# Half of the last batch's down products behind the experts, second sum closed at expert 26, last logits first

## The chip, the cores and the metric

The kernel runs on one core of a Trainium2 chip. The metric is the device time of one execution in microseconds, the median of several runs. The engines are PE (TensorE), DVE (VectorE), ACT (ScalarE), POOL (GpSimd) and SP (SyncE, which here only starts DMAs). The DMAs that SP starts run on hardware queue q1, those that POOL starts on software queue q0; both use the same 16 DMA engines.

## The reference

For four batches of 512 tokens with 512 channels, a bidirectional recurrence (decay scans forward and backward) gives `flat`. On `flat` runs a mixture of experts and a shared expert, and x is added:

```
logits = flat @ gate_w.T; scores = sigmoid(logits)
topk_idx, topk_w = route_tokens(scores, bias_corr)      # 4 of 32 experts, grouped
xe = zeros(E, 256, D).at[e_flat, pos].set(flat[tok], mode='drop')
ye = relu2(xe @ up_w.T) @ down_w.T                      # per expert, H = 256
routed = sum over the 4 choices of topk_w * ye[expert, pos]
shared = relu2(flat @ shared_up_w.T) @ shared_down_w.T  # HS = 1024
out = x + routed + shared
```

`pos` is a token's place in its expert's list (at most 256 rows per expert). relu2(x) is the square of max(x, 0).

## The kernel before

Every matmul product is split into three (`three`, lines 352 to 356): high by high, high by low, low by high part, accumulated in one PSUM bank. The program has three stages.

**Batches.** ACT and DVE compute `flat` in 16 tiles of 128 channels, four to a batch. For each batch b PE turns the rows (`turn_tile`), makes the logits (12 matmuls, `turn_rows`), turns them (`turn_logits`), and computes the shared expert in eight blocks: `up(b, j)` is 12 matmuls into one of the two ring banks 4 and 5, ACT squares it and DVE makes the low part (`h_low`), and `down(b, j)` adds 3 matmuls to each of the four banks 0 to 3 (`acc`), one per 128 tokens. After block 7 ACT copies the banks into `y` (`sum_out`) and POOL adds them to `out` (`add_shared`, four DMAs of 256 KB). In between DVE chooses the experts (`choose`, ending in the mask), PE makes the positions from the mask (`positions`), DVE turns them into slot numbers (`slots`), and POOL sends the token rows into `slot_rows` by 16 indirect DMAs (`send`). In the last batch `choose` has the low parts of blocks 0 and 1 within it.

**Experts.** SP loads an expert's 256 slots and weights (four buffers, `raw` and `xe`). In step e PE turns expert e+1's rows (`turn_expert`, banks 6 and 7), does `expert_up` of e (24 matmuls of 256 columns) and `expert_down` of e-1 (12 of 512 columns, banks 0 and 1). ACT scales the result into `y` (`results`, two tiles per expert, buffers of even and odd experts apart), and POOL scatters it with add by two indirect DMAs (`add_result`, line 1160). Even experts go to `half_sum`, odd ones to `out`; a scatter waits for the one two experts before. The last even expert, 30, goes to `out` and waits for 29; 31 waits for 30. Expert 31's result also waits on ACT until 29's scatter has left `y`.

**Merge.** SP loads `half_sum` in four DMAs of 1 MB, one per batch, into `raw` (line 347), once 28's scatter has landed and the weights in that buffer are split. POOL waits for all scatters and adds the four to `out` (line 1170); the kernel ends when these have landed.

The order on each engine is that of the code, written by hand; `s_` names are semaphores.

Of the kernel before, what the change touches and what calls it, by code (L numbers as in the profile page):

```python
# [33 lines left out]
NZ = E * CAP * ROW // (P * ZW * ZREP)  # L34
ZHALF = 2
EXP_KLIM = 10686474581524.463
RAW = 4


def adaln_moe_kernel(nc, xT, kT, xrow, cond, wdec, ubon, gateT, bias, upT, downT, supT, sdownT, out):  # L40
# [4 lines left out]
    with ctx:  # L45
# [149 lines left out]
        s_half, s_whole = [sem(f"s_half_sum_loaded{n}") for n in range(B)], sem("s_half_sum_added")  # L195
        s_zhalf = sem("s_half_sum_zeroed")

        NT = B * NC
# [44 lines left out]
        def chunk(parts_, q):  # L243

            up, dn = parts_
            return up[:, q, :] if q < NC else dn[:, 2 * (q - NC):2 * (q - NC) + 2, :].rearrange("p j c -> p (j c)")

        def half_of(b):
# [34 lines left out]
        def _(sp):  # L283
# [58 lines left out]

            sp.wait_ge(s_sc[0], 32 * (E // 2 - 1))
            for b in range(B):
# [6 lines left out]
        def _(pe):  # L351
# [14 lines left out]
            def first_batch():  # L366


                for c in range(NC):
# [8 lines left out]
                    for j in range(EARLY):  # L378
                        ins = three(acc[j][:, :], [w[:, c, j * P:(j + 1) * P] for w in sup], flat, c == 0, c == NC - 1)
                        if c == NC - 1:  # L380
                            ins.then_inc(s_early, 1)

            def turn_rows(b):

                pe.wait_ge(s_flat, NC * (b + 1))
                for i in (0, 1):
                    turn_tile(b, i)
                pe.wait_ge(s_flo, NC * (b + 1))
                pe.wait_ge(s_pint, b)
                for c in range(NC):  # L390
                    ins = three(misc[0:E, :], [gate_hi[:, c, :], gate_lo[:, c, :]],
                                [x[b % 2][:, c, :] for x in (flat_hi, flat_lo)], c == 0, c == NC - 1)
                ins.then_inc(s_lg, 1)
                for i in (2, 3):
                    turn_tile(b, i)
# [81 lines left out]
            def expert_down(e, u):  # L477
                pe.wait_ge(s_ehl, e + 1)
                pe.wait_ge(s_dnl, e + 1)
                w = expert_weights(u, True)  # L480
                for h in range(NS):
                    if isinstance(e, int) and e == 0:
                        pe.wait_ge(s_accf, NI * B)
                    wait(pe, s_y, 2 * (e - 1) + h + 1)
                    for hb in range(NH):
                        ins = three(ybank[h][:, :], [x[:, u % 2, hb * CAP + h * P:hb * CAP + (h + 1) * P] for x in (hh, hl)],
                                    [x[:, hb, :] for x in w], hb == 0, hb == NH - 1)
                    ins.then_inc(s_yd, 1)

            for b in range(B - 1):  # L490
# [10 lines left out]
                for j in range(NJ):  # L501
# [8 lines left out]
                    down(b, j)  # L510
                    if j == 2:
                        positions(b)

            turn_rows(B - 1)
# [19 lines left out]

            turns(pe, step)

        @block.scalar
        def _(act):
# [61 lines left out]
            def post(J):  # L600
# [13 lines left out]
                act.activation(hq[:, J % 2, :], relu, ACT.Square).then_inc(s_sq, 1)  # L614
                act.wait_ge(s_sq, J + 1)
                if J >= 3:
                    last = J - 3
                    if last % NJ == NJ - 1:
                        act.wait_ge(s_acc, NI * (last // NJ + 1))
                    else:  # L620
                        act.wait_ge(s_dn, last - last // NJ + 1)
                act.activation(hh[:, J % 3, :], hq[:, J % 2, :], ACT.Copy).then_inc(s_hh, 1)  # L622

            def sum_out(b):

                if b < B - 1:
                    act.wait_ge(s_lgt, b + 2)
                for i in range(NI):
# [93 lines left out]
            for n in range(NT + 1):  # L722
# [23 lines left out]
                if s >= 1 and c == 0:  # L746
                    if s == 1:
                        early_blocks()
                    else:
                        rows_out(s - 1, (0, 1))  # L750
                    logits_out(s - 1)
                    if s > 1:
                        rows_out(s - 1, (2, 3))
                post_at(n, 2)
# [4 lines left out]
            for j in range(NJ):  # L759
# [23 lines left out]
        def _(dve):  # L783
# [99 lines left out]
            def h_low(J):  # L883
                dve.wait_ge(s_hh, J + 1)
                dve.tensor_tensor(hl[:, J % 3, :], hq[:, J % 2, :], hh[:, J % 3, :].bitcast(FP),  # L885
                                  ALU.subtract).then_inc(s_hl, 1)
# [161 lines left out]
            def split_h(e, u):  # L1048
                dve.wait_ge(s_esq, e + 1)
                if isinstance(e, int) and e == 0:  # L1050
                    dve.wait_ge(s_acc, NI * B)
                if not (isinstance(e, int) and e < 2):
# [5 lines left out]
            def xt_low(e, i, u):  # L1058
# [4 lines left out]
                if isinstance(e, int) and e == 1:  # L1063
                    dve.wait_ge(s_acc, NI * B)
                link(dve.tensor_copy(wx[:, u, :][:, :, None], xe[:, u, :, bass.ds(e + C, 1)].bitcast(FP)))
# [16 lines left out]

            turns(dve, step)


        @block.gpsimd
        def _(pl):
# [47 lines left out]
            for b in range(B):  # L1135
# [4 lines left out]
                send(b)  # L1140
            add_shared(B - 1)

            def add_result(e):
# [4 lines left out]
                elif e == 1:  # L1148
                    for i in range(NI):
                        pl.wait_ge(s_added[i], 16 * B)  # L1150
# [21 lines left out]
            pl.wait_ge(s_whole, 16 * B)  # L1172

# [33 lines left out]
```

## Time and profile before

| | us |
|---|---|
| median of 3 runs | 562.75 (562.39 to 564.19) |
| the profiled execution | 561.77 |
| its span in the trace | 560.0 |
| PE busy | 422.5 |
| DVE busy | 394.2 |
| ACT busy | 347.7 |
| POOL busy | 218.0 |

The span begins at the first record and ends at the last; 1.77 us of the time lie outside it. Start times below count from the span's start.

### The profile page before, as it was taken

Reading aid. Unit: us, or ns where it says so; the run is one execution under the profiler, and the core shown is the slowest. Engines: PE = TensorE matmul, PEld = TensorE weight load, DVE = VectorE, ACT = ScalarE, POOL = GpSimd, SP = SyncE. Lnnn points to the kernel's source line nnn. Section 1 sums busy time; section 2 is a strip of 40 time slices with the busy share of each in tenths; the row PEclk is TensorE's granted clock in tenths of the full one; section 3 lists DMA queues with packets and bytes.
Section 4 is the critical chain, followed back from the end, with each engine's and each line's share of the span. In section 5 each row is a group of like instructions: output and inputs, shape, how many; then the busy total and the mean of one; then the engine's idle time right before and its main releaser. Section 6 shows DMA issues by size and latency. Waiting matters only on the chain. (4 is left out here: it accounts for less than half of the span.)

```text
span 560.0 us, 7879 instructions
## 1 busy us (share of the span) xinstructions
PE 422.5 (75%) x2365; PEld 352.6 (63%) x2365; DVE 394.2 (70%) x738; ACT 347.7 (62%) x528; POOL 218.0 (39%) x164
## 2 busy tenths in 40 slices
PE   0043792877789797989998999999999999995000
PEld 0022572655566565767887989999999999994000
DVE  5999689999899969994513677777777677771000
ACT  5655483765567484553544688888888888883000
POOL 1000000038501852057474175566655666553330
PEclk9997796997999898999999899999999999999555
DMA  7899864567911215008505987788997778819596
GB/s 245 330 338 415 301 256 163 211 251 240 260 47 38 83 62 75 2 13 321 77 15 202 335 264 264 258 282 262 302 276 263 263 273 255 220 23 322 81 173 126
DMA packets 46971, 114.63 MB, mean 205 GB/s; under 512 B 13701, under 2 KB 13829, under 8 KB 46880
## 3 DMA queue, kind: packets, MB, share of 16 engines
q1 hardware_dynamic: 22256, 73.15, 37.5%
q0 software_dynamic: 18752, 18.53, 18.4%
q10 hardware_dynamic: 5936, 22.63, 10.2%
q8 instruction: 12, 0.20, 0.1%
q14 instruction: 15, 0.12, 0.1%
HBM read 73.22 MB, written 70.25 MB: 256 GB/s over the span
## 5 line engine op out<-in xcount | busy, mean ns | idle before, releaser
L1131 POOL DMA_INDIRECT slot_rows<-token_rows,slot_of_choice x64 | 76.2, 1191 | 88.1 <-issue 58.7
L1160 POOL DMA_INDIRECT out_rows<-y,slot_token x34 | 62.2, 1829 | 52.1 <-ACT y L711 40.4
L1160 POOL DMA_INDIRECT half_sum<-y,slot_token x30 | 56.2, 1875 | 50.4 <-ACT y L711 45.7
L354 PE MATMUL bank<-shared_down,h_hi 128*128 128x512 f32 x128 | 54.0, 422 | 22.1 <-DVE h_lo L885 20.3
L1040 DVE TENSOR_TENSOR parts<-work,parts 128x1024 fp32r<-128x1024 f32 x32 | 39.2, 1225 | 41.8 <-ACT parts L672 41.7
L711 ACT ACTIVATE y<-bank,slot_weight 128x512 f32<-128x512 f32 x64 | 43.8, 689 | 30.4 <-PE bank L356 20.8
L354 PE MATMUL bank<-parts,shared_up 128*128 128x512 f32 x128 | 53.0, 414 | 3.8 <-ACT token_rows L653 2.2
L355 PE MATMUL bank<-shared_down,h_hi 128*128 128x512 f32 x128 | 51.8, 405 | 0.0
L356 PE MATMUL bank<-shared_down,h_lo 128*128 128x512 f32 x128 | 51.7, 404 | 0.0
L355 PE MATMUL bank<-parts,shared_up 128*128 128x512 f32 x128 | 51.6, 403 | 0.0
L356 PE MATMUL bank<-parts,shared_up 128*128 128x512 f32 x128 | 51.4, 401 | 0.0
L354 PE MATMUL bank<-parts,h_hi 128*128 128x512 f32 x128 | 50.3, 393 | 0.0
L355 PE MATMUL bank<-parts,h_hi 128*128 128x512 f32 x128 | 50.2, 392 | 0.0
L356 PE MATMUL bank<-parts,h_lo 128*128 128x512 f32 x128 | 49.9, 390 | 0.0
L1122 POOL IOTA token_rows<- 128x64 int32 x4 | 4.9, 1218 | 109.7 <-DMA slot_rows<-zeros 109.7
L354 PEld LDWEIGHTS bank<-shared_down,h_hi 128*128 128x128 f32 x128 | 25.3, 197 | 33.3 <-DVE h_lo L885 25.8
L354 PE MATMUL bank<-parts,gate_hi 128*32 128x512 f32 x16 | 7.8, 485 | 49.1 <-DVE parts L880 49.1
L885 DVE TENSOR_TENSOR h_lo<-h_square,h_hi 128x512 fp32r<-128x512 f32 x32 | 21.9, 685 | 26.6 <-ACT h_hi L622 26.6
L1045 DVE TENSOR_TENSOR parts<-work,parts 128x1024 fp32r<-128x1024 f32 x32 | 39.0, 1219 | 1.5 <-ACT parts L677 1.5
L844 DVE TENSOR_TENSOR_SCAN work<-decay,work 128x512 f32<-128x512 f32 x32 | 39.0, 1219 | 0.0
L841 DVE TENSOR_TENSOR_SCAN work<-decay,work 128x512 f32<-128x512 f32 x32 | 38.9, 1217 | 0.0
L354 PE MATMUL bank<-xt,parts 128*128 128x256 f32 x128 | 37.9, 296 | 0.0
(157 smaller groups left out, 1231.1 us busy)
## 6 DMA issues: line engine op xcount, KB each, us to landing
slot_rows<-zeros ACTq DMA_DIRECT2D x7, 2560.0 KB, 13.1
slot_rows_in<-slot_rows SPq DMA_DIRECT2D x32, 560.0 KB, 6.2
work<-upT SPq DMA_DIRECT2D x32, 512.0 KB
work<-downT SPq DMA_DIRECT2D x32, 512.0 KB
work<-kT SPq DMA_DIRECT2D x16, 256.0 KB, 4.6
work<-xT SPq DMA_DIRECT2D x16, 256.0 KB, 3.7
half_sum<-zeros ACTq DMA_DIRECT2D x2, 2048.0 KB, 8.4
out_rows<-y POOLq DMA_DIRECT2D x16, 256.0 KB, 6.6
```

What stands on the lines that cost most here:

```text
L354: pe.matmul(dst, lhs[0], rhs[0], start=first, stop=False)
L355: pe.matmul(dst, lhs[0], rhs[1], start=False, stop=False)
L356: return pe.matmul(dst, lhs[1], rhs[0], start=False, stop=last)
L711: act.activation(yb[:, 2 * (u % 2) + h, :], ybank[h][:, :], ACT.Copy, scale=wx[:, u, h:h + 1]).then_inc(s_y, 1)
L841: return dve.tensor_tensor_scan(dst, decay(n), src, 0.0, ALU.mult, ALU.add)
L844: return link(dve.tensor_tensor_scan(x[:, ::-1], decay(n), x[:, ::-1], 0.0, ALU.mult, ALU.add))
L885: dve.tensor_tensor(hl[:, J % 3, :], hq[:, J % 2, :], hh[:, J % 3, :].bitcast(FP), ALU.subtract).then_inc(s_hl, 1)
L1040: dve.tensor_tensor(parts[u % 2][:, 1, 0:UPW], raw[:, u, 0:UPW], parts[u % 2][:, 0, 0:UPW].bitcast(FP), ALU.subtract).then_inc(s_upl, 1)
L1045: dve.tensor_tensor(parts[u % 2][:, 1, UPW:UPW + DNW], raw[:, u, UPW:UPW + DNW], parts[u % 2][:, 0, UPW:UPW + DNW].bitcast(FP), ALU.subtra ...
L1122: pl.iota(rowt[:, x, :, C + E:ROW].bitcast(I32), pattern=[[P, NI], [0, ROW - C - E]], base=b * T, channel_multiplier=1).then_inc(s_numbere ...
L1131: pl.indirect_dma_start(rows[:, :], bass.IndirectOffsetOnAxis(ap=place_of[:, b, i * K + k:i * K + k + 1], axis=0), rowt[:, x, i, :], None, ...
L1160: pl.indirect_dma_start(dst[:, :], bass.IndirectOffsetOnAxis(ap=token[:, e % RAW, h:h + 1], axis=0), yb[:, 2 * x + h, :], None, compute_op ...
```

## The change

1. `SERIAL = 4`: experts 28 to 31 all go to `out`, each waiting for the one before; `half_sum` is complete with expert 26, and SP's loads of it wait for 26 in place of 28.
2. The last batch's blocks no longer go through `h_hi` and `h_lo`: their parts are kept for all eight blocks in the columns of `shared_up` that have been used (`last_h`). The down products of its token tiles 2 and 3 come after the last `up` in banks 2 and 3 and stay there through the experts; those of tiles 0 and 1 come after the last expert in banks 0 and 1, once ACT has read these (`last_down`, 24 matmuls each, which waits for all eight blocks).
3. `sum_out` and `add_shared` of the last batch are gone. DVE adds the four banks to the loaded `half_sum` of the last batch; POOL merges batches 0 to 2 and then the last in two halves (512 KB each). Waits on these adds and on the accumulators count to three batches.
4. The last batch's logits of channels 0 and 1 come after `down(2, 6)`, those of 2 and 3 ahead of its row turns, `down(2, 7)` after them; ACT takes the logits before the rows.

```diff
+SERIAL = 4
@@ sync
-            sp.wait_ge(s_sc[0], 32 * (E // 2 - 1))
+            sp.wait_ge(s_sc[0], 32 * (E - SERIAL) // 2)
@@ tensor
+            def last_down(i):
+                pe.wait_ge(s_hl, NJ * B)
+                pe.wait_ge(s_accf, NI * (B - 2) + i + 1)
+                if i < NS:
+                    pe.wait_ge(s_y, 2 * (E - 1) + i + 1)
+                for j in range(NJ):
+                    ins = three(acc[i][:, :], [last_h(x, j)[:, i, :] for x in (0, 1)], [w[:, j, :] for w in sdn], j == 0, j == NJ - 1)
+                ins.then_inc(s_acc, 1)
...
             turn_rows(B - 1)
-            turn_logits(B - 1)
+            down(B - 2, NJ - 1)
             for j in range(4):
                 up(B - 1, j)
-            down(B - 1, 0)
             positions(B - 1)
             counts()
-            for j in range(1, NJ):
-                if j + 3 < NJ:
-                    up(B - 1, j + 3)
-                down(B - 1, j)
+            for j in range(4, NJ):
+                up(B - 1, j)
+            for i in range(NS, NI):
+                last_down(i)
             turn_expert(0, 0, 0)
...
             turns(pe, step)
+            for i in range(NS):
+                last_down(i)
@@ scalar
-            sum_out(B - 1)
...
                     for x in range(NI):
-                        act.wait_ge(s_added[x], 16 * B)
+                        act.wait_ge(s_added[x], 16 * (B - 1))
@@ vector
+            dve.wait_ge(s_half[B - 1], 16)
+            for x in range(NI):
+                i = (x + NS) % NI
+                dve.wait_ge(s_acc, NI * (B - 1) + x + 1)
+                dve.tensor_tensor(half_of(B - 1)[:, i, :], acc[i][:, :], half_of(B - 1)[:, i, :], ALU.add).then_inc(s_last, 1)
@@ gpsimd
-            add_shared(B - 1)
...
-                elif e >= E - 2:
+                elif e >= E - SERIAL:
                     pl.wait_ge(s_sc[1 - x], 32 * ((e + 1) // 2))
...
-                dst = half_sum if x == 0 and e < E - 2 else out
+                dst = half_sum if x == 0 and e < E - SERIAL else out
...
-            for b in range(B):
+            for b in range(B - 1):
                 pl.wait_ge(s_half[b], 16)
...
+            for n in range(NI // NS):
+                i = (n + 1) * NS % NI
+                pl.wait_ge(s_last, NS * (n + 1))
+                pl.dma_start(out[(B - 1) * T + i * P:(B - 1) * T + (i + NS) * P, :].rearrange("(i p) c -> p i c", p=P),
+                             half_of(B - 1)[:, i:i + NS, :], accum_op=ALU.add).then_inc(s_whole, 16)
```

First place: PE in the last batch, from the fourth `up` to the fifth. `parts,shared_up` is an `up`, `shared_down,h_hi` a `down`, `r_mask` the positions and counts. Before:

```order
L356 MATMUL bank5<-parts1,shared_up1 128x512
L354 MATMUL bank0<-shared_down0,h_hi 128x512 [waits s_acc_copied,s_h_lo]
...
L354 MATMUL bank1<-shared_down0,h_hi 128x512 [waits s_acc_copied]
...
L356 MATMUL bank3<-shared_down0,h_lo 128x512
L434 MATMUL bank6<-r_mask16,before 128x32 [waits s_mask]
...
L444 MATMUL bank7<-r_mask_sum,ones 128x32
L354 MATMUL bank4<-parts1,shared_up0 128x512 [waits s_ring_free]
```

The same place in the changed kernel, and from there the end of PE's work ahead of the experts:

```order
L362 MATMUL bank5<-parts1,shared_up1 128x512
L460 MATMUL bank6<-r_mask16,before 128x32 [waits s_mask]
...
L470 MATMUL bank7<-r_mask_sum,ones 128x32
L360 MATMUL bank4<-parts1,shared_up0 128x512 [waits s_ring_free]
...
L360 MATMUL bank2<-shared_down0,shared_up0 128x512 [waits s_acc_copied,s_h_lo]
...
L360 MATMUL bank3<-shared_down0,shared_up0 128x512 [waits s_acc_copied,s_h_lo]
...
L483 MATMUL bank6<-ident_for_slots,slot_rows_in 128x128 [waits s_spare_slots,s_gathered0]
```

The twelve matmuls of `down(3, 0)` no longer stand between the last `up` and the positions, and only two banks are filled before the experts.

Second place: POOL from expert 28's scatter to the end. Before:

```order
L1160 DMA half_sum<-y,slot_token 2048x512 [waits s_y_scaled,s_scattered0,s_slot_weight]
...
L1160 DMA out_rows<-y,slot_token 2048x512 [waits s_y_scaled,s_scattered1,s_slot_weight]
...
L1160 DMA out_rows<-y,slot_token 2048x512 [waits s_y_scaled,s_scattered0,s_slot_weight]
...
L1170 DMA out_rows<-work 128x4x512 [waits s_half_sum_loaded0,s_scattered1,s_scattered0]
L1170 DMA out_rows<-work 128x4x512 [waits s_half_sum_loaded1]
L1170 DMA out_rows<-work 128x4x512 [waits s_half_sum_loaded2]
L1170 DMA out_rows<-work 128x4x512 [waits s_half_sum_loaded3]
```

And in the changed kernel:

```order
L1198 DMA out_rows<-y,slot_token 2048x512 [waits s_y_scaled,s_scattered1,s_slot_weight]
...
L1198 DMA out_rows<-y,slot_token 2048x512 [waits s_y_scaled,s_scattered0,s_slot_weight]
...
L1208 DMA out_rows<-work 128x4x512 [waits s_half_sum_loaded0,s_scattered1,s_scattered0]
L1208 DMA out_rows<-work 128x4x512 [waits s_half_sum_loaded1]
L1208 DMA out_rows<-work 128x4x512 [waits s_half_sum_loaded2]
L1213 DMA out_rows<-work 128x2x512 [waits s_last_sum] x2
```

Expert 28's scatter has moved from `half_sum` to `out` and now waits for 27's (`s_scattered1`), 29's for 28's; the last merge is cut in two that wait for DVE's adds.

## Rows read from the trace of the kernel before

**Rows 1.** Chain of waits that ended last: start us, length us, what.

```profile
527.25 3.99 issue
531.25 5.35 POOL out_rows L1170 x4
```

**Rows 2.** Timeline of POOL, the last scatters: start, length, engine, line, operation, [idle before].

```profile
490.69 1.54 POOL L1160 DMA_INDIRECT out_rows<-y,slot_token  x1 [2.36 <-ACT y L711]
...
497.08 1.54 POOL L1160 DMA_INDIRECT half_sum<-y,slot_token  x1 [2.44 <-ACT y L711]
...
503.40 1.54 POOL L1160 DMA_INDIRECT out_rows<-y,slot_token  x1 [2.42 <-issue]
505.25 2.04 POOL L1160 DMA_INDIRECT out_rows<-y,slot_token  x1 [0.30 <-issue]
516.35 1.54 POOL L1160 DMA_INDIRECT out_rows<-y,slot_token  x1 [9.06 <-ACT y L711]
...
523.86 1.54 POOL L1160 DMA_INDIRECT out_rows<-y,slot_token  x1 [4.11 <-DMA out_rows<-y,slot_token]
```

**Rows 3.** Windows: PE, PEld, DVE, ACT, POOL busy, PE clock, DMA share, GB/s.

```profile
540.00:542.00 2.00, 0.00 (x0) 0.00 (x0) 0.00 (x0) 0.00 (x0) 0.00 (x0) 0.50 1.14 207
```

**Rows 4.** Timeline, 502 to 515 us: SP's loads of half_sum, DVE, PE's last matmul, ACT.

```profile
502.14 4.16 SPq L347 DMA_DIRECT2D work<-half_sum  x4
...
504.64 1.23 DVE L1045 TENSOR_TENSOR parts<-work,parts 128x1024 fp32r<-128x1024 f32 x1 [1.55 <-ACT parts L677]
...
511.02 0.39 PE L356 MATMUL bank<-parts,h_lo 128*128 128x512 f32 x1
...
514.81 1.27 ACT L711 ACTIVATE y<-bank,slot_weight 128x512 f32<-128x512 f32 x2 [5.52 <-DMA out_rows<-y,slot_token]
```

**Rows 5.** DMA queues, 502 to 515 us: packets, MB, share of 16 engines.

```profile
q1 hardware_dynamic: 1439, 2.88, 68.1%
q0 software_dynamic: 288, 0.52, 22.3%
```

**Rows 6.** Timeline of the last batch's routing, 267 to 303 us, all engines.

```profile
267.24 0.69 DVE L885 TENSOR_TENSOR h_lo<-h_square,h_hi 128x512 fp32r<-128x512 f32 x1 [0.76 <-ACT h_hi L622]
...
270.93 0.69 DVE L885 TENSOR_TENSOR h_lo<-h_square,h_hi 128x512 fp32r<-128x512 f32 x1
...
273.17 0.19 PE L434 MATMUL bank<-r_mask,before 128*128 128x32 f16 x1
...
273.73 0.29 DVE L999 TENSOR_SCALAR r_beyond_capacity<-bank 128x128 f32<-128x128 f32 x1 [2.10 <-PE bank L437]
...
277.02 1.07 POOL L1131 DMA_INDIRECT slot_rows<-token_rows,slot_of_choice  x1 [5.25 <-issue]
...
296.67 1.31 POOL L1131 DMA_INDIRECT slot_rows<-token_rows,slot_of_choice  x1 [0.30 <-issue]
...
299.25 1.75 SPq L330 DMA_DIRECT2D slot_rows_in<-slot_rows  x4
...
302.48 0.17 DVE L1065 COPY slot_weight<-slot_rows_in 128x2 f32<-128x2 f32 x1 [4.21 <-DMA slot_rows_in<-slot_rows]
```

**Rows 7.** Timeline of the first experts, 301 to 332 us, ACT and PE.

```profile
301.84 2.65 ACT L634 ACTIVATE y<-bank 128x512 f32<-128x512 f32 x4 [5.43 <-PE bank L356]
304.38 1.08 ACT L684 ACTIVATE xt<-bank 128x512 fp32r<-128x512 f32 x2
...
318.99 1.27 ACT L711 ACTIVATE y<-bank,slot_weight 128x512 f32<-128x512 f32 x2 [2.29 <-DMA out_rows<-y]
...
303.69 0.80 PE L457 MATMUL bank<-ident_for_slots,slot_rows_in 128*128 128x128 f32 x8
...
324.48 1.11 PE L457 MATMUL bank<-ident_for_slots,slot_rows_in 128*128 128x128 f32 x8 [0.45 <-DVE h_hi L1070]
...
331.50 1.11 PE L457 MATMUL bank<-ident_for_slots,slot_rows_in 128*128 128x128 f32 x8 [0.23 <-DVE xt L1070]
```

**Rows 8.** Window of PE's first expert, columns as in rows 3.

```profile
308.00:310.00 2.00, 2.00 (x12) 2.00 (x11) 2.00 (x5) 0.33 (x1) 0.00 (x0) 0.50 1.10 295
```

More of the change, by code:

```diff
@@ L196, in adaln_moe_kernel @@
         s_zhalf = sem("s_half_sum_zeroed")
+        s_last = sem("s_last_sum")
         NT = B * NC
@@ L246, in chunk, with last_h @@
             return up[:, q, :] if q < NC else dn[:, 2 * (q - NC):2 * (q - NC) + 2, :].rearrange("p j c -> p (j c)")
+        def last_h(x, j):
+            return sup[x][:, :, j * P:(j + 1) * P]
         def half_of(b):
@@ L381, in first_batch, with logits_of @@
                             ins.then_inc(s_early, 1)
+            def logits_of(b, channels):
+                pe.wait_ge(s_flo, NC * b + channels[-1] + 1)
+                pe.wait_ge(s_pint, b)
+                for c in channels:
+                    ins = three(misc[0:E, :], [gate_hi[:, c, :], gate_lo[:, c, :]],
+                                [x[b % 2][:, c, :] for x in (flat_hi, flat_lo)], c == 0, c == NC - 1)
+                if channels[-1] == NC - 1:
+                    ins.then_inc(s_lg, 1)
             def turn_rows(b):
                 pe.wait_ge(s_flat, NC * (b + 1))
+                if b == B - 1:
+                    logits_of(b, (2, 3))
                 for i in (0, 1):
                     turn_tile(b, i)
[L388 to L393, printed above, removed]
+                if b < B - 1:
+                    logits_of(b, (0, 1, 2, 3))
+                else:
+                    turn_logits(b)
                 for i in (2, 3):
@@ L482, in expert_down @@
                     if isinstance(e, int) and e == 0:
-                        pe.wait_ge(s_accf, NI * B)
+                        pe.wait_ge(s_accf, NI * (B - 1))
                     wait(pe, s_y, 2 * (e - 1) + h + 1)
@@ L509, in _ @@
                         up(b, NJ - 1)
-                    down(b, j)
+                    if b < B - 2 or j < NJ - 1:
+                        down(b, j)
                     if j == 2:
                         positions(b)
+                    if b == B - 2 and j == NJ - 2:
+                        logits_of(B - 1, (0, 1))
             turn_rows(B - 1)
-            turn_logits(B - 1)
+            down(B - 2, NJ - 1)
             for j in range(4):
                 up(B - 1, j)
-            down(B - 1, 0)
             positions(B - 1)
             counts()
-            for j in range(1, NJ):
-                if j + 3 < NJ:
-                    up(B - 1, j + 3)
-                down(B - 1, j)
+            for j in range(4, NJ):
+                up(B - 1, j)
+            for i in range(NS, NI):
+                last_down(i)
             turn_expert(0, 0, 0)
@@ L615, in post @@
                 act.wait_ge(s_sq, J + 1)
+                if b == B - 1:
+                    act.activation(last_h(0, j), hq[:, J % 2, :].rearrange("p (i t) -> p i t", i=NI), ACT.Copy).then_inc(s_hh, 1)
+                    return
                 if J >= 3:
@@ L624, in sum_out @@
             def sum_out(b):
-                if b < B - 1:
-                    act.wait_ge(s_lgt, b + 2)
+                act.wait_ge(s_lgt, b + 2)
                 for i in range(NI):
@@ L748, in _ @@
                         early_blocks()
-                    else:
+                    elif s < B:
                         rows_out(s - 1, (0, 1))
@@ L752, in _ @@
                     if s > 1:
-                        rows_out(s - 1, (2, 3))
+                        rows_out(s - 1, (2, 3) if s < B else (0, 1, 2, 3))
                 post_at(n, 2)
@@ L884, in h_low @@
                 dve.wait_ge(s_hh, J + 1)
+                if J // NJ == B - 1:
+                    dve.tensor_tensor(last_h(1, J % NJ), hq[:, J % 2, :].rearrange("p (i t) -> p i t", i=NI),
+                                      last_h(0, J % NJ).bitcast(FP), ALU.subtract).then_inc(s_hl, 1)
+                    return
                 dve.tensor_tensor(hl[:, J % 3, :], hq[:, J % 2, :], hh[:, J % 3, :].bitcast(FP),
@@ L1050, in split_h @@
                 if isinstance(e, int) and e == 0:
-                    dve.wait_ge(s_acc, NI * B)
+                    dve.wait_ge(s_acc, NI * (B - 1))
                 if not (isinstance(e, int) and e < 2):
@@ L1063, in xt_low @@
                 if isinstance(e, int) and e == 1:
-                    dve.wait_ge(s_acc, NI * B)
+                    dve.wait_ge(s_acc, NI * (B - 1))
                 link(dve.tensor_copy(wx[:, u, :][:, :, None], xe[:, u, :, bass.ds(e + C, 1)].bitcast(FP)))
@@ L1149, in add_result @@
                     for i in range(NI):
-                        pl.wait_ge(s_added[i], 16 * B)
-                elif e >= E - 2:
+                        pl.wait_ge(s_added[i], 16 * (B - 1))
+                elif e >= E - SERIAL:
                     pl.wait_ge(s_sc[1 - x], 32 * ((e + 1) // 2))
@@ L1171, in _ @@
                              accum_op=ALU.add).then_inc(s_whole, 16)
-            pl.wait_ge(s_whole, 16 * B)
+            for n in range(NI // NS):
[3 more added lines that the diff above has]
+                             half_of(B - 1)[:, i:i + NS, :], accum_op=ALU.add).then_inc(s_whole, 16)
+            pl.wait_ge(s_whole, 16 * (B - 1 + NI // NS))
 def kernel(**inputs):
```

## The prediction

> **What bounds the kernel now.** I read the chain of waits first. It is short: POOL waits 3.99 us for nothing an engine does and then issues the four merges at 531.25 [rows 1]. The span ends at 560.0, so whatever happens, 28.75 us follow the merges' start. In them the DMA engines are full (share 1.14, 207 GB/s) and nothing else runs [rows 3]. The question is what sets 531.25. The POOL timeline answers: PE's last matmul ends at 511.4 [rows 4], and from 503.40 on each scatter waits for the one before. Expert 29 starts at 503.40, 30 at 516.35, 31 at 523.86, the merges at 531.25 [rows 1, 2]. A link of this chain with nothing else on the DMA engines takes 7.51 us (523.86 - 516.35) or 7.39 us (531.25 - 523.86). The link 29 to 30 takes 12.95 us, because SP's four loads of 1 MB start at 502.14 [rows 4] and move beside it: 2.88 MB of loads against 0.52 MB of scatter [rows 5]. That is 5.45 us more than a free link.
>
> Before this the experts follow one another every 6.32 us (503.40 - 497.08, [rows 2]), PE bound. So a start of the experts that is earlier moves everything behind it. I split the working in two: how much earlier the experts run (A), and how the tail sits against their end (B).
>
> **A. The start of the experts.** *Routing.* The mask of the last batch cannot profit from earlier logits: within `choose` DVE waits for the high part of block 1 (0.76 us, [rows 6]), which comes out of the second `up`, and ahead of the second `up` PE has the same matmuls as before in another order. What the logits gain therefore turns into a wait of DVE on block 0. I cost this edit at nothing. What does move is the positions. Before, `down(3, 0)` stood before them, and they ran at 273.17; the mask was there by then, and DVE waited 2.10 us for them [rows 6]. The matmul rate: from 273.17 to the row turns at 303.69 PE did four `up` and seven `down`, 132 matmuls and 0.5 us of small ones, 0.2275 us each [rows 6, 7]. Without the 12 of `down(3, 0)` the positions come 2.7 us earlier. But DVE has the low part of block 2 at 270.93 for 0.69 us [rows 6], so `slots` starts at 271.6 in place of 273.73: 2.1 us. The 16 sends (277.02 to 298.0) and the loads at 299.25 are queued straight behind it and keep their length, so expert 0's rows arrive 2.1 us earlier, at 300.4 in place of 302.48 [rows 6].
>
> *PE.* It leaves 48 matmuls behind, 10.9 us, so it no longer reaches the turns at 303.69 but at about 293, plus a new wait: `last_down` waits for all eight blocks, so after the last `up` (270.4 + 0.5 + 48 x 0.2275 = 281.8) PE stands some 3 us for block 7's three steps on ACT and its low part on DVE (0.69 us, [rows 6]). About 295.7 is still ahead of 300.4. So PE, which before set the start with 1.2 us to spare behind the data, is now 4.7 us ahead of it; most of the 10.9 us is not gained here.
>
> *ACT.* Before, its first copy for expert 0 came at 304.38, behind the four copies of `sum_out` from 301.84 [rows 7]. These are gone, so the copy follows the turns by 0.4 us: 300.8. The experts' first work moves by 304.38 - 300.8 = **3.6 us**.
>
> *The first stalls.* ACT's first result waited 2.29 us for `add_shared`'s DMAs until 318.99, and with that PE waited 0.45 us at 324.48 and 0.23 us at 331.50, each time with turns of 1.11 us in place of 0.80 [rows 7]. Those four DMAs are gone. I take **1.3 us** back.
>
> *Clock.* PE already pays for a stretch at 1.2 GHz (granted clock 0.50) in its first expert before [rows 8]. After some 5 us without work it will pay again; I take the same cost. With no slow stretch the start would be 1 us better, with all of expert 0 slow 1.2 us worse.
>
> A = 4.9 us. Bounds: 2.1 (the data's shift alone) plus half the stalls, 2.8; and 3.6 + 1 + 1.3 = 5.9.
>
> **B. The tail, in the old times.** With 28 in the chain there are four serial links in place of two full ones, and this speaks against the change. Each link is 7.5 us for a full expert, more than PE's 6.32. Expert 28's scatter is nearly empty: it started at 497.08 and had landed at 502.14, when SP's loads could go [rows 2, 4]. With 1.2 us from a landing to the next start this is a link of 6.3 us. The loads now wait for expert 26, which starts two periods before 28, at 484.4, and at a full link's pace has landed by 491, and for the free buffers, one each 6.32 us, the last behind DVE's split at 504.64 as before [rows 4]. So the four loads no longer come together, but one of 1 MB lies beside each of the links 27, 28 and 29. If four cost 5.45 us, one costs 1.4 us; the empty links have less to be slowed, so I take 0.5 for 27 and 28 and 0.7 for 29:
>
> - 27 starts at 490.69 [rows 2]; link 7.5 + 0.5: 28 starts at 498.7 (before 497.08).
> - link 6.3 + 0.5: 29 starts at 505.5 (before 503.40).
> - link 7.5 + 0.7: 30 starts at 513.7 (before 516.35).
> - 7.5 and 7.4: the merges start at 528.6 in place of 531.25.
>
> B = 2.65 us. Bounds: with links bounded by PE and no load beside them, 503.40 + 3 times 7.5 = 525.8, a gain of 5.45; with 1.4 us on each of the three, 531.1, a gain of 0.15.
>
> The Trainium skill (DMA: Bandwidth & Descriptors, section Queues, rings and completion order) says that a DMA engine takes the queues that have work in turn, packet by packet. By that rule a load only shares with a scatter, and 0.52 MB of it beside a link would cost at most some 1.7 us; the link of 12.95 us lies above what the rule gives.
>
> *The last batch's sum.* PE's two `last_down` wait for expert 31's result, which waits on ACT for 29's scatter to leave `y` (before at 514.81, [rows 4]; now near 512.5). Then 48 matmuls of 0.2275 us, 10.9 us, and two adds on DVE of about 0.7 us each: done at 525.5, or 5 to 11 us later at 1.2 GHz. The half that needs this is the last of five DMAs. POOL takes 5.35 us for its issues [rows 1] and the DMA engines need some 15 us for the three merges ahead. Cost nothing; cover about 15 us. `down(2, 7)` has moved behind the row turns; its reader, `sum_out(2)`, comes 7 us later. The merges move the same 4 MB, so 28.75 us stay.
>
> **Sum.** Merges at 531.25 - 4.9 - 2.65 = 523.7, span 552.45, with the 1.77 us outside the span 554.2. The profiled execution (561.77) lay 0.98 us below the median of 562.75, so the median is **555.2 us**, 1.3% less.
>
> **Rivals.**
>
> 1. *The chain is not slowed by the single loads.* For it: the DMA engines are nearly idle there apart from the scatters. Gain 5.45 in B, with A at 4.9 to 5.9: 552.4 to 551.4 us.
> 2. *The experts start no earlier than the data allow, or B gives nothing.* For it: expert 0 needs the queue SP, PE, ACT, DVE, PE, and the restart at 1.2 GHz can eat the shift. A 2.8 with B 2.65 gives 557.3; with B 0.15, 559.8.
> 3. *Slower: the loads hold the scatters.* The place is the links 27 to 29. If a scatter is held 5.45 us by whatever load is ahead of it, be it one of 1 MB or four, the merges start at 490.69 + 7.5 + 6.3 + 7.5 + 14.9 + 3 x 5.45 = 543.3, 12 us later, and with A = 4.9 the time is 569.9. It decides from a hold of 3.7 us a link: then 526.9 + 11.1 is 6.7 us late, the time 564.6. For it: 29's one hold was that long. Against it: 2.88 MB passed beside that one, not 1 MB.
> 4. *The change doesn't do what it says: the down products behind the experts set the end and not hide.* This needs PE to be 15 us later than worked out. I give it 1 in 100.
>
> **How the numbers follow.** The forecast (553 to 557) has 0.52. Rival 1, up to 553, has 0.16. Rival 2, 557 to 561, has 0.18. Rival 3 with a part of its hold, 561 to 564.4, has 0.07, and slower than that 0.06, with rival 4 0.07. A measurement of this kernel can tell 0.3% (1.7 us) from no change: faster 0.86, same 0.07, slower 0.07. The range, 551 to 560, takes in the bounds of A and B: 562.75 - 5.9 - 5.45 = 551.4 and 562.75 - 2.8 - 0.15 = 559.8.
>
> **What would show it.** In the profile after: `slots` of the last batch near 271.6 and expert 0's rows near 300.4; PE idle some 4 to 5 us ahead of the first turns, with a slow stretch behind; the first ACT result with no wait for a DMA; experts every 6.32 us; the scatters of 28 to 31 near 493.8, 500.6, 508.8, 516.3 and the merges near 523.7; PE's last work done near 520, and 28.75 us from the merges' start to the end. Wrong would be: positions no earlier (then A falls to 2 us or less), links of 28 and 29 above 10 us (rival 3), or a merge that waits on DVE.

## The result and the profile after

| | before | after |
|---|---|---|
| median, on the same chip | 563.07 (562.39 to 564.19, 4 runs) | 556.52 (555.89 to 557.23, 4 runs) |
| profiled execution | 561.77 | 556.21 |
| its span | 560.0 | 554.5 |
| PE, DVE, ACT, POOL busy | 422.5, 394.2, 347.7, 218.0 | 427.8, 396.1, 345.6, 213.6 |

The ratio is 0.9876, 95% interval 0.9853 to 0.9899: 1.2% faster. All times in us. The span fell by 5.5, and I split it as the prediction did.

The chain of waits that ended last (start, length, what) answers to [rows 1]:

```profile
521.54 4.26 issue
525.81 3.98 POOL out_rows L1208 x3
529.78 2.43 POOL out_rows L1213 x2
```

From the start of the merges to the end it is 554.5 - 525.81 = 28.69, before 28.75. So the whole gain lies ahead of 525.81, and the last merge, cut in two behind DVE's adds, costs nothing.

POOL's timeline, the last five scatters (first tile of each; start, length, engine, line, operation, [idle before]), answers to [rows 2]:

```profile
484.54 1.54 POOL L1198 DMA_INDIRECT out_rows<-y,slot_token  x1 [2.36 <-ACT y L743]
...
493.68 2.29 POOL L1198 DMA_INDIRECT out_rows<-y,slot_token  x1 [5.19 <-DMA out_rows<-y,slot_token]
...
500.97 1.54 POOL L1198 DMA_INDIRECT out_rows<-y,slot_token  x1 [3.15 <-DMA out_rows<-y,slot_token]
...
510.26 1.54 POOL L1198 DMA_INDIRECT out_rows<-y,slot_token  x1 [5.90 <-ACT y L743]
...
518.14 1.55 POOL L1198 DMA_INDIRECT out_rows<-y,slot_token  x1 [4.48 <-DMA out_rows<-y,slot_token]
```

These are experts 27 to 31. Expert 27 starts at 484.54, before at 490.69: **A, the earlier experts, gave 6.15**. From 27 to the merges it is now 525.81 - 484.54 = 41.27, before 531.25 - 490.69 = 40.56: **B, the tail, lost 0.7**. 6.15 - 0.71 + 0.06 = 5.5. Each number is from one execution; the last experiment shows how far two executions of one kernel lie apart.

The last batch's routing and the first experts, all engines, answer to [rows 6] and [rows 7]:

```profile
263.85 0.69 DVE L916 TENSOR_TENSOR shared_up<-h_square,shared_up 128x512 fp32r<-128x512 f32 x1 [3.55 <-ACT shared_up L647]
...
268.43 0.23 DVE L1016 TENSOR_TENSOR r_mask<-r_pairs_of_choices 128x128 f16<-128x128 f16 x1
...
270.26 0.69 DVE L916 TENSOR_TENSOR shared_up<-h_square,shared_up 128x512 fp32r<-128x512 f32 x1
270.87 0.28 DVE L1033 TENSOR_SCALAR r_beyond_capacity<-bank 128x128 f32<-128x128 f32 x1
...
284.15 0.50 PE L360 MATMUL bank<-shared_down,shared_up 128*128 128x512 f32 x1 [2.73 <-DVE shared_up L916]
...
299.85 0.17 DVE L1099 COPY slot_weight<-slot_rows_in 128x2 f32<-128x2 f32 x1 [14.62 <-DMA slot_rows_in<-slot_rows]
...
299.87 0.88 PE L483 MATMUL bank<-ident_for_slots,slot_rows_in 128*128 128x128 f32 x8 [2.92 <-DMA slot_rows_in<-slot_rows]
...
300.44 1.08 ACT L716 ACTIVATE xt<-bank 128x512 fp32r<-128x512 f32 x2 [17.07 <-PE bank L483]
...
312.23 0.67 ACT L743 ACTIVATE y<-bank,slot_weight 128x512 f32<-128x512 f32 x1
...
319.48 0.81 PE L483 MATMUL bank<-ident_for_slots,slot_rows_in 128*128 128x128 f32 x8
...
325.82 0.79 PE L483 MATMUL bank<-ident_for_slots,slot_rows_in 128*128 128x128 f32 x8
```

The logits now come early and DVE pays for it with a wait of 3.55 for the first high part. `slots` starts at 270.87 (before 273.73), with no wait for PE. PE stands 2.73 ahead of `last_down` and 2.92 ahead of the turns. ACT's first copy comes at 300.44 (before 304.38), its first result waits for no DMA, and PE's turns at 325.82 are those which came at 331.50: 5.68 earlier by the fifth expert, and 6.15 by the 27th.

### The profile page after: what moved, and what is told of

It is laid out like the page before. It is cut to its first block and busy times, and to the rows that moved or that the text cites. A ratio compares the mean times of both kernels' runs of the same rounds, so it can differ in the third digit from the quotient of the medians.

```text
span 554.5 us, 7867 instructions
## 1 busy us (share of the span) xinstructions
PE 427.8 (77%) x2365; PEld 356.3 (64%) x2365; DVE 396.1 (71%) x742; ACT 345.6 (62%) x524; POOL 213.6 (39%) x161
## 3 DMA queue, kind: packets, MB, share of 16 engines
q1 hardware_dynamic: 22256, 73.15, 37.9%
## 5 line engine op out<-in xcount | busy, mean ns | idle before, releaser
L1198 POOL DMA_INDIRECT out_rows<-y,slot_token x36 | 64.7, 1798 | 57.8 <-ACT y L743 34.4
L1198 POOL DMA_INDIRECT half_sum<-y,slot_token x28 | 51.7, 1847 | 52.2 <-ACT y L743 47.9
L360 PE MATMUL bank<-shared_down,h_hi 128*128 128x512 f32 x96 | 42.6, 444 | 21.2 <-DVE h_lo L919 19.5
L362 PE MATMUL bank<-shared_down,h_lo 128*128 128x512 f32 x96 | 40.3, 420 | 0.0
L361 PE MATMUL bank<-shared_down,h_hi 128*128 128x512 f32 x96 | 40.2, 419 | 0.0
L360 PEld LDWEIGHTS bank<-shared_down,h_hi 128*128 128x128 f32 x96 | 19.7, 205 | 30.3 <-DVE h_lo L919 24.0
L360 PE MATMUL bank<-xt_odd,parts 128*128 128x256 f32 x128 | 37.2, 291 | 0.0
```

The source lines that it names most:

```text
L360: pe.matmul(dst, lhs[0], rhs[0], start=first, stop=False)
L361: pe.matmul(dst, lhs[0], rhs[1], start=False, stop=False)
L362: return pe.matmul(dst, lhs[1], rhs[0], start=False, stop=last)
L1198: pl.indirect_dma_start(dst[:, :], bass.IndirectOffsetOnAxis(ap=token[:, e % RAW, h:h + 1], axis=0), yb[:, 2 * x + h, :], None, compute_op ...
```

## The experiments

Two questions were open. Why did the tail lose 0.7 where 2.65 were expected? And is A made by the routing, the place of the down products, or the logits' order? "Theory 1" for the tail is that SP's loads of `half_sum` make the links long; the rivals are that the links are long by themselves, or that the tail's cut doesn't matter.

**The tail's cut undone in the changed kernel.**

```diff
-SERIAL = 4
+SERIAL = 2
```

> The change with the second sum closed at expert 28 again (SERIAL = 2), all else kept. Theory 1 (the whole gain is the earlier start of the experts, and the tail of the change is even 0.7 us longer): the scatters come as in the kernel before, 6.2 us earlier: expert 29 starts at 497.2, 30 about 12.95 us later at 510.1, the merges at 525.0 in place of 525.8; span about 553.8, a median 0.8 us under the changed kernel's 556.5. Theory 2 (closing at 26 is worth the 2.65 us of the prediction's term B): 559.2 us.

Measured 555.88 (555.65 to 556.47, 4 runs), ratio 0.9858 (0.9813 to 0.9903), span 553.9. The merges start at 525.30. The tail's cut has no part in the gain: 27 to the merges takes 525.30 - 484.31 = 40.99 here and 41.27 in the changed kernel.

**The tail's cut alone in the kernel before** (its three places of 2 turned into `SERIAL = 4`).

> The kernel before with nothing but the second sum closed at expert 26 (SERIAL = 4). Theory 1: the links are those of the changed kernel (28 starts 9.1 us after 27, 29 7.3 us later, 30 9.3, 31 7.9, merges 7.7), so the merges start at 531.9 in place of 531.25 and the time is 563.5 us, no difference that can be measured. Theory 2: merges at 528.6, 560.1 us.

Measured 563.66 (562.76 to 567.66, 10 runs), ratio 1.0009 (0.9981 to 1.0036), span 562.2. No difference, from the other side: the merges start at 533.32, 27 at 491.50, 41.82 apart. Both runs together say that B was worth nothing.

**The loads cut to a quarter**, in the changed kernel and with the tail's cut undone. Of the second sum only the first 128 rows of each batch are loaded.

```diff
-    sp.dma_start(half_of(b), half_sum[b * T:(b + 1) * T, :]...)
+    sp.dma_start(half_of(b)[:, 0:1, :], half_sum[b * T:b * T + P, :]...)
```

> The change with the four loads of half_sum cut to one of their four token tiles each (256 KB in place of 1 MB; three quarters of the second sum are left out of the result). It prices what the loads do to the serial links. If the single loads slow the links, as theory 1 has it, links 27, 28, 29 go from 9.1, 7.3 and 9.3 us to about 7.5, 6.3 and 7.5, and the merges start 4 to 4.5 us earlier, near 521.5; span about 550.2. If the links are that long for another reason (the serial wait itself), they keep their lengths to 0.5 us and the merges stay near 525.8.

Measured 555.35 (1 run), span 553.6. The theory had a span of 550.2 and missed: the tail shrank by 0.83 only, to 525.04 - 484.60 = 40.44.

> As the last, with SERIAL = 2: four loads of 256 KB together behind expert 28's scatter, the chain 29, 30, 31 alone. If the 12.95 us of link 29 is made by 4 MB of loads, it falls to 8 to 9 us and the merges start near 520.5 to 521; span about 549.5. If the link waits for something else, such as expert 31's result on ACT, it stays near 13 us and the merges at 525.

Measured 553.6 (1 run), span 551.9, in between: expert 29's link went from 12.61 (509.82 - 497.21, with `SERIAL = 2` and whole loads) to 9.79, not to the 8 to 9 expected, and the merges start at 523.31. At this point the loads seemed to be only a part of it. The links themselves had to be measured with the loads out of the way.

**The loads nearly taken out**, `SERIAL = 4`: each load is 128 rows of 16 numbers, nearly all of the second sum is left out.

```diff
-    sp.dma_start(half_of(b), half_sum[b * T:(b + 1) * T, :]...)
+    sp.dma_start(half_of(b)[:, 0:1, 0:16], half_sum[b * T:b * T + P, 0:16]...)
```

> The changed kernel with each load of half_sum cut to one block of 128 rows x 16 numbers (8 KB in place of 1 MB; the loads are still issued and waited for, but nearly all of the second sum is left out of the output). Theory 1: the loads hold back the scatters' packets, so that the chain of the changed kernel carries 3 to 4 us of them: the links become 7.4, 5.9, 8.7, 7.9 and 7.7 us (27 to 31) where they were 9.1, 7.3, 9.3, 7.9 and 7.7, the merges start near 522.2 in place of 525.8, the span is 550.9. Theory 2: the links are as long as they are for another reason (the descriptors, the accumulating packets, the landings) and quartering the loads had already shown all that they cost: span 553.0 or more.

Measured 551.06 (1 run), span 549.3, still shorter than expected. POOL's timeline:

```profile
484.05 1.54 POOL L1198 DMA_INDIRECT out_rows<-y,slot_token  x1 [2.38 <-ACT y L743]
...
490.99 1.54 POOL L1198 DMA_INDIRECT out_rows<-y,slot_token  x1 [2.99 <-ACT y L743]
...
496.71 1.54 POOL L1198 DMA_INDIRECT out_rows<-y,slot_token  x1 [2.32 <-ACT y L743]
...
505.43 1.54 POOL L1198 DMA_INDIRECT out_rows<-y,slot_token  x1 [4.76 <-ACT y L743]
...
513.32 1.54 POOL L1198 DMA_INDIRECT out_rows<-y,slot_token  x1 [4.50 <-DMA out_rows<-y,slot_token]
...
520.68 3.98 POOL L1208 DMA_DIRECT2D out_rows<-work  x3 [3.96 <-issue]
```

Each link is the distance of two starts:

| link | predicted | loads nearly out | quarter loads | after | after, again |
|---|---|---|---|---|---|
| 27 | 8.0 | 6.94 | 8.23 | 9.14 | 9.46 |
| 28 | 6.8 | 5.72 | 5.94 | 7.29 | 7.35 |
| 29 | 8.2 | 8.72 | 10.10 | 9.29 | 8.83 |
| 30 | 7.5 | 7.89 | 8.21 | 7.88 | 7.87 |
| 31 | 7.4 | 7.36 | 7.96 | 7.67 | 7.53 |
| sum | 37.9 | 36.63 | 40.44 | 41.27 | 41.04 |

The loads meet links 27 to 29. These take 25.72 after (25.64 again) and 21.38 with the loads nearly out: **the loads cost 4.3**. With quarter loads they take 24.27, 2.9 above the free links. Links 30 and 31 meet no load in any of them and differ by 0.3 and 0.6 all the same, which is the spread of such a link; it kept the quarter loads' sum long, and the 2.9 of that one execution may hold as much of it in each link.

Against its own free link of 8.72, measured in the changed kernel, link 29 pays 4.2 for all four loads in the kernel before (12.95) and 3.9 in the changed kernel with `SERIAL = 2` (12.61). So 4 MB cost about the same in one link and over three, some 1 us per MB. Four quarter loads in that one link, 1 MB together, cost 1.1 (9.79), which fits the bytes; the 2.9 does not settle it either way.

The serial waits of the first two links together cost nothing: with the loads nearly out 29 starts 12.66 after 27 (496.71 - 484.05), and with `SERIAL = 0`, where 28 and 29 wait only for the scatter two experts before, 12.65 (497.29 - 484.64). That is the experts' own pace.

How a load costs a scatter is seen in the DMA queues over short stretches (packets, MB, share of 16 engines). The changed kernel, 486.6 to 489.9, expert 27's scatter having been issued at 484.54:

```profile
q1 hardware_dynamic: 466, 0.94, 85.4%
q8 instruction: 1, 0.02, 1.8%
q0 software_dynamic: 22, 0.01, 1.6%
```

The same, 489.9 to 492.8:

```profile
q1 hardware_dynamic: 336, 0.67, 71.8%
q0 software_dynamic: 266, 0.13, 29.3%
```

With the loads nearly out, 486.2 to 490.0, expert 27's scatter having been issued at 484.05:

```profile
q0 software_dynamic: 281, 0.13, 27.3%
q1 hardware_dynamic: 144, 0.01, 3.0%
```

Without a load the whole scatter has passed by 5.95 after its start (490.0 - 484.05). With the load it has hardly begun 5.4 after it (489.9 - 484.54), and then goes through beside the second load. The kernel before did the same to expert 29, 503.4 to 508.9:

```profile
q1 hardware_dynamic: 789, 1.58, 94.2%
```

and 509.0 to 514.5:

```profile
q1 hardware_dynamic: 529, 1.05, 53.6%
q0 software_dynamic: 284, 0.52, 52.0%
```

Not one packet of the scatter for 5.5 from its start at 503.40 on, and then all of it beside 1.05 MB of load. [rows 5] is the sum of the two stretches and hid this: it read as sharing from the start. Which load holds which scatter is seen in the first packets. A scatter with no load beside it has its first packet 2.11 after its start (loads nearly out). In the changed kernel scatters 27, 28 and 29 start at 484.54, 493.68 and 500.97; the first packets of the first, third and fourth load come at 486.23, 495.64 and 500.82, and those of the three scatters at 489.68, 498.76 and 504.06, each 3.1 to 3.5 behind its load's. The first and the third load had no packet under way yet when their scatter was issued; they were ahead of its first packet all the same. The run with one `up` more (below) shows the other side. Its scatter 28 is issued at 495.67 while the second load is moving, and the third load has its first packet only at 498.02. The queues there, 495.7 to 498.0:

```profile
q1 hardware_dynamic: 57, 0.09, 11.0%
q0 software_dynamic: 137, 0.00, 3.0%
```

The first tile's packets come at once, 2.12 after the start. So one load whose packets begin before the scatter's are due holds these back until it is nearly through (0.94 of 1.05 MB have passed in the first of the windows above, with 22 packets of the scatter); once they have begun, the two share.

**The same bytes in smaller loads.**

```diff
-    sp.dma_start(half_of(b), half_sum[b * T:(b + 1) * T, :]...)
+    for i in range(NI):
+        sp.dma_start(half_of(b)[:, i:i + 1, :], half_sum[b * T + i * P:b * T + (i + 1) * P, :]...)
```

> The changed kernel, whole, with each load of 1 MB issued as four loads of 256 KB one behind the other; the output is unchanged. Theory 1 (a scatter's packets start only when what the loads have already queued is through): nothing changes, link 27 stays near 9.1 and link 28 near 7.3, median 556.5, span 554.5 within 0.7. Rival (the scatter waits for one transfer, and shares between transfers): links 27 and 28 fall by 0.9 and 1.3, as they did with loads of a quarter, and the span is near 552.5.

Measured 556.52 (555.07 to 557.56, 4 runs), ratio 0.9883 (0.983 to 0.9936), span 553.4. 27 to the merges takes 524.70 - 483.80 = 40.90 against 41.27 and 41.04: nothing. The queues up to 5.4 after the start of scatter 27, here 483.8 to 489.2:

```profile
q1 hardware_dynamic: 517, 0.95, 56.1%
q0 software_dynamic: 181, 0.07, 9.1%
```

In the changed kernel (484.54 to 489.94) it is 25 packets of the scatter and not 181. So the sharing does begin earlier with transfers of 256 KB: the first packet comes 3.30 after the start in place of 5.14. The link hardly gains by it, 8.86 in place of 9.14: the packets went by the rival and the time by theory 1. The hold of the first packets is therefore not the price by itself. Links 27 and 28 together take 16.63 here, 16.43 and 16.81 in the changed kernel's two profiles, and 16.25 with one `up` more, where the first tile of scatter 28 is not held.

**The logits' order undone.** `turn_rows`, `down(2, 7)` and ACT's order as before.

```diff
-                if b == B - 1:
-                    logits_of(b, (2, 3))
...
-                    if b < B - 2 or j < NJ - 1:
-                        down(b, j)
+                    down(b, j)
...
-            down(B - 2, NJ - 1)
+            turn_logits(B - 1)
```

> The change with the order of the last batch's logits undone (row turns of tiles 0 and 1, logits, row turns, down(2, 7) ahead of them, rows before logits on ACT), all else kept. The prediction's reason: choose waits for block 0 and 1 anyway, so the mask comes at the same time within 0.7 us, slots 0 to 0.7 us later than 270.87, and the time is 556.5 to 557.2 us. Rival: the earlier logits carry the part of the shift that the prediction missed (0.8 us of routing and more behind it): slots at 273 or later and the time 558.5 us or more.

Measured 556.88 (555.93 to 557.68, 4 runs), ratio 0.9878 (0.9825 to 0.9932), span 555.4. `slots` moves by 0.29 (271.16 against 270.87). In the median nothing is to be told from no change, as the prediction had it.

**One `up` more ahead of the positions**: twelve matmuls where `down(3, 0)` stood.

```diff
-            for j in range(4):
+            for j in range(5):
                 up(B - 1, j)
             positions(B - 1)
             counts()
-            for j in range(4, NJ):
+            for j in range(5, NJ):
```

> The change with one more up (12 matmuls, 2.7 us) ahead of the positions, none after it lost: PE's total is the same. If the routing chain (positions, slots, sends, loads) sets the start of the experts, slots go from 270.87 to about 273.2, expert 0's rows from 299.85 to 302.2, and the time rises by 2.3 to 2.7 us to 559 us. If the start is set by ACT having lost sum_out or by PE's smaller load, the time stays at 556.5 us.

Measured 558.97 (558.06 to 560.92, 10 runs), ratio 0.993 (0.9905 to 0.9955), span 556.3. DVE's timeline of the last batch's `slots`:

```profile
272.89 0.29 DVE L1033 TENSOR_SCALAR r_beyond_capacity<-bank 128x128 f32<-128x128 f32 x1 [2.11 <-PE bank L463]
```

2.02 later than after, with the wait of 2.10 of [rows 6] back. Expert 0's first copy on ACT moved by 2.32 to 302.76 and expert 27's scatter by 2.35 to 486.89; the median by 2.45. The 2.02 by which `slots` move go whole into the end, with 0.3 to 0.4 on top.

**All four `last_down` behind the experts.**

```diff
-            for i in range(NS, NI):
-                last_down(i)
...
-            for i in range(NS):
-                last_down(i)
+            for x in range(NI):
+                last_down((x + NS) % NI)
```

> The change with all four of the last batch's down products behind the experts, those of tiles 2 and 3 first, straight after expert 31: nothing of them is left ahead of the experts. The prediction's reason (PE is ahead of the data by some 3 to 5 us, and 15 us of cover lie at the end): the start of the experts stays, unless PE comes back colder; PE's last work ends near 527 in place of 520, DVE's last add near 528, still ahead of the last merge; time 556.5 us, at most 0.7 us more or less. Rival (the half ahead of the experts keeps PE's clock up, the end has no cover): 1 to 3 us slower by the first experts at 1.2 GHz, or more at the merge.

Measured 556.11 (555.46 to 558.26, 4 runs), ratio 0.9874 (0.9817 to 0.9931), span 554.6. PE reaches the turns 48 matmuls earlier, and expert 27's scatter starts at 484.58 against 484.54. DVE's last add comes at 527.04, behind the start of the merges, and costs nothing either. The experts' start is the data's alone; where the 96 down products stand doesn't matter.

**All experts of the second sum kept, the loads last.** With `SERIAL = 0` expert 30 goes to `half_sum` too, 30 and 31 are not serial to one another, and the four loads start only once 30 has landed.

```diff
-SERIAL = 4
+SERIAL = 0
```

> The changed kernel with SERIAL = 0: the second sum closes at expert 30, experts 30 and 31 are not serial to one another, and all four loads start only then. Theory 1 (the chain of landings sets the start of the merges, and loads beside the merges cost their own share of the 16 engines): expert 29 lands near 504.5, 31 is scattered near 506 and lands near 514, merges start near 515.5, 10 us earlier than in the changed kernel, but the 4 MB of loads (about 15 us of all engines) then run beside 31 and the merges and give back 8 to 13: span 552 to 557.5. Rival (the merges are bound by the accumulating writes and loads beside them are nearly free): span near 546.

Measured 554.27 (553.47 to 555.85, 4 runs), ratio 0.9841 (0.9786 to 0.9896), span 552.7. POOL's timeline of 31 and the merges:

```profile
507.33 1.55 POOL L1198 DMA_INDIRECT out_rows<-y,slot_token  x1 [0.30 <-issue]
...
520.05 1.35 POOL L1208 DMA_DIRECT2D out_rows<-work  x1 [9.31 <-DMA work<-half_sum]
...
533.43 2.40 POOL L1213 DMA_DIRECT2D out_rows<-work  x2 [7.00 <-DVE work L1122]
```

The merges start 5.8 earlier than after, with the first load, and end 32.65 after their start in place of 28.69: the queues of 513.0 to 531.8 show the loads' 4.19 MB beside 1.49 MB of q0. Of 5.8 some 4 are given back. The merges were expected near 515.5; the first load held them to 520.05 (the wait of 9.31), and DVE's four adds, which wait for the fourth load until 531.85, hold the last merge by 7.00. Against the split loads on the same chip it is 2.25 less. Because that is small, I repeated it beside the unaltered changed kernel in more rounds.

> The changed kernel as it stands, beside the version with SERIAL = 0 on the same chip. It should be at 556.5 us and 0.988 of the kernel before, links 27 to 31 of 9.1, 7.3, 9.3, 7.9 and 7.7 us.

> The version with SERIAL = 0 a second time, in more rounds, beside the changed kernel. Theory (the engines of the transfers are full from the loads' start to the end, and the transfers that the chain of serial landings kept apart run together): 554.3 us, about 2.2 us under the changed kernel, merges from 520, span 552.7. Rival (the gain was the spread of one set of runs): 556.5, no different from the changed kernel.

Measured: the changed kernel 556.42 (554.96 to 557.41, 6 runs), ratio 0.9878 (0.9849 to 0.9907); with `SERIAL = 0` 555.05 (553.73 to 555.83, 6 runs), ratio 0.9843 (0.9814 to 0.9872). The medians are 1.4 apart where 2.2 were expected, and the intervals overlap. It is the fastest version measured, twice; that it beats the changed kernel by 1.4 to 2.2 is likely and not settled. The changed kernel's own profile here has expert 27's scatter at 483.52 and a span of 553.2, so two executions of one kernel differ by 1.0 in A.

## Why the prediction was right, and where it was wrong

Forecast 555.2, measured 556.5, inside the range and inside the 553 to 557 of the likeliest case. The sum hides two misses of opposite sign: A gave 1.25 more than forecast, B 3.4 less. That the total fits is in part luck. A is the difference of two executions, and the changed kernel's two profiles alone differ by 1.0 in it.

- *What sets the end.* Right: the chain of serial scatters, then 28.7 that stay.
- *Routing.* `slots` was forecast at 271.6 and came at 270.87. The positions' shift held, shown by the run with one `up` more (2.02 of 2.86). The rest is the mask, 0.67 earlier (268.43 against 269.10), which the prediction's sum left where it was; with the logits' order undone it comes at 268.72, so at most 0.29 of this is the logits'.
- *PE.* A wait of some 3 ahead of `last_down`: 2.73. PE idle 4.7 ahead of the turns: 2.92, because the rows came 0.55 earlier than forecast (299.85 against 300.4) and PE was done about 1.2 later. That most of PE's 10.9 is not gained was right, and shown: with all `last_down` moved nothing changes.
- *ACT and stalls.* First copy 3.94 earlier (forecast 3.6). The stalls show at PE's turns for experts 3 to 6. Before:

```profile
317.56 0.79 PE L457 MATMUL bank<-ident_for_slots,slot_rows_in 128*128 128x128 f32 x8
...
338.14 0.85 PE L457 MATMUL bank<-ident_for_slots,slot_rows_in 128*128 128x128 f32 x8
```

After:

```profile
313.17 0.79 PE L483 MATMUL bank<-ident_for_slots,slot_rows_in 128*128 128x128 f32 x8
...
332.13 0.81 PE L483 MATMUL bank<-ident_for_slots,slot_rows_in 128*128 128x128 f32 x8
```

The shift is 4.39 at expert 3's turns (317.56 - 313.17), ahead of the stalls, 5.68 at expert 5's (331.50 - 325.82) and 6.01 at expert 6's. The two stalls gave 1.29, the 1.3 of the prediction. What it had not counted are 0.45 in the first expert's work (from 3.94 to 4.39) and 0.47 behind the stalls (from 5.68 to 6.15), of which 0.33 come at once, by expert 6's turns. **A was 6.15 against 4.9, above its bound of 5.9**: 0.34 of it is the first copy, 0.45 and 0.47 are these two. Neither is traced to its cause, and each is smaller than the 1.0 between two executions.
- *Clock.* The slow stretch in the first expert came again at the same cost, as forecast. The granted clock is 0.76 over 299.80 to 306.85 and was 0.78 over 303.60 to 311.22, which is 1.7 us of clock lost in each.
- *Logits.* Nothing, as forecast.
- *The tail.* **The step that failed is the discount behind "if four cost 5.45, one costs 1.4": the empty links "have less to be slowed", so 0.5, 0.5 and 0.7 were taken.** The loads were priced at 1.7 and cost 4.3, which is three times 1.4; the prediction's own bound with 1.4 on each link, a gain of 0.15, was nearer. The chain free of loads was forecast as 37.9 - 1.7 = 36.2 and is 36.63, but by luck: the first two links were taken as 13.8 and are 12.66, the third as 7.5 and is 8.72. Free of loads, 40.56 - 36.63 = 3.9 would have come. The loads' 4.3 ate it, and the last 0.3 is the spread of links 30 and 31. Closing the second sum earlier spread the four loads over three links and made them no cheaper: 4.3 there, 4.2 in the one link before. Rival 3's mechanism, a load that holds the scatter's packets, is there, at about 1.4 a link and far from the 3.7 at which it decides.
- *Two readings behind that.* Expert 29's link of 12.95 was compared with a free link of 7.5, but its own free link is 8.72 (below); the loads cost it 4.2, not 5.45. And [rows 5] took 502 to 515 in one.
- *The rule on queues.* By the Trainium skill (DMA: Bandwidth & Descriptors, section Queues, rings and completion order) an engine takes the queues with work in turn. The prediction gave at most 1.7 for a load by it. The stretch of 1.05 MB beside 0.52 MB agrees with the rule; the 5.5 before it, with no packet of q0, does not show a queue with work that gets its turn; 2.1 of them pass without any load too. Whether the scatter's descriptors reach the engines late while a load is moving, or are there and not taken, no run here shows.
- *The last sum.* Nothing, as forecast. PE's `last_down(0)` began at the lower of its two clocks (granted 0.54 from 509.5 to 513.2, 1.00 from 513.3 on):

```profile
509.56 0.54 PE L360 MATMUL bank<-shared_down,shared_up 128*128 128x512 f32 x1 [4.34 <-ACT y L743]
509.90 0.63 PE L361 MATMUL bank<-shared_down,shared_up 128*128 128x512 f32 x1
510.32 0.63 PE L362 MATMUL bank<-shared_down,shared_up 128*128 128x512 f32 x1
...
513.28 0.39 PE L360 MATMUL bank<-shared_down,shared_up 128*128 128x512 f32 x1
513.51 0.39 PE L361 MATMUL bank<-shared_down,shared_up 128*128 128x512 f32 x1
```

Behind a wait of 4.34 the matmuls start 0.43 apart until 513.28 and 0.23 apart from there, 1.7 lost (3.72 for nine matmuls in place of 2.05); DVE's last add is done at 523.0, 2.8 ahead of the merges' start, and the half that needs it is the last in the queue.

## What to carry to other kernels

Price the loads beside a chain of dependent DMAs by all that meets the chain, and grant no discount for spreading them: here 4 MB cost 4.2 us in one link and 4.3 us over three. Look at the queues in stretches that end where the dependent packets begin; one window over both phases reads as sharing and hides the hold. Measure each link free of loads before taking a surplus from it: one of them was longer than its neighbours by 0.8 us and more by itself. And when an engine is relieved ahead of a data-bound start, ask what the data wait for: here twelve matmuls ahead of the positions were worth 2 us and forty-eight behind them nothing.

## What the runs showed of the hardware that was not expected

- A software-queue scatter has its first packet 2.11 us after its start with no load moving. With a load of 1 MB whose packets begin before that, it has it 5.14, 5.08 and 3.09 us after (links 27 to 29), 3.1 to 3.5 us behind the load's first packet; with 4 MB queued ahead it began after 1.58 MB, not after all 4. With loads cut to 256 KB, one behind the other, it has its first packet after 3.30 us, and the links together cost the same.
- The link of expert 29 is longer than those of 30 and 31 with nearly no load, 8.72 against 7.89 and 7.36. Its packets are no slower, the last one ends 6.77 after the start of 29 and 6.67 after that of 30; POOL's next start follows 1.95 behind the last packet, against 1.23 in link 30. In it the same landing also releases ACT's `results(31)`, and POOL's next scatter starts 1.53 or 1.54 behind ACT's first copy in all twelve profiles with this link (after: 508.73 and 510.26; before: 514.81 and 516.35; loads nearly out: 503.89 and 505.43), though its own operand has long been ready. What POOL waits for there is open.
- Issuing one tile of a scatter takes POOL 1.54 or 1.55 in links 30 and 31, where DVE is idle, and up to 2.57 (split loads, 492.66) where DVE works beside it. No run separates the two.
